# A graph layer's second layer norm, moved from VectorE to ScalarE

### What does this kernel compute?

```python
x = layernorm(x + relu(attention(x, adj) + bias))      # softmax over the neighbours, per head
x = layernorm(x + (adj @ x) / clip(sum(adj, 2), 1))    # layernorm: (x - mean) / sqrt(var + 1e-5)
```

### What does the change do?

`finish` now only subtracts and takes the negative mean. In the next period ScalarE squares each tile with the mean as bias and the sum accumulated (`last_deviation`), takes the root, and, after VectorE made a scale and a bias of it (`last_scale`), normalises each tile (`last_normalise`). The first norm centres in `u` in place of `uc`, and the residual is loaded into the tile of gathered rows once these are read, in place of `uc`; the store of the output comes later in the queue, with the load of x behind it. On VectorE keys of group 3 are taken ahead of `list_states`, the split comes ahead of the dense branch, and the first aggregated pair is read ahead of `row_scores`, the return one-hots later.

```diff
-        residual = uc
+        centred = uc
...
+        residual = [gathered[p][:, :, :].rearrange("p a c -> p (a c)")[:, 0:T * F].rearrange("p (t f) -> p t f", t=T)
+                    for p in range(2)]
...
             def load_residual(b):
 
-                sp.wait_ge(y_stored, Y0 + 48 * b.j)
-                row_dmas(sp, x, b.j, residual, False, residual_loaded)
+                sp.wait_ge(gathered_read, ATTEND0 + b.j + 1)
+                row_dmas(sp, x, b.j, residual[b.p], False, residual_loaded)
...
                 if next_b:
                     load_adj(next_b, range(4 + EARLY, T))
-                if b.j:
-                    store_y(batches[b.j - 1])
                 load_residual(b)
                 if after_next:
                     load_adj(after_next, range(4))
+                if b.j:
+                    store_y(batches[b.j - 1])
+                if after_next:
                     load_x(after_next)
                     write_table(after_next)
...
             def gather_rows(b):
                 pool.wait_ge(table_written[b.p], 48 * (b.r + 1))
-                pool.wait_ge(gathered_read, ATTEND0 + b.j - 1)
+                pool.wait_ge(residual_added, ATTEND0 + b.j - 1)
...
+            def last_deviation(b):
+                act.wait_ge(mean_ready, b.j + 1)
+                for t in range(T):
+                    last = act.activation(sq[:, t, :], centred[:, t, :], ACT.Square, bias=last_stat[:, 0, t:t + 1],
+                                          accum_out=last_stat[:, 1, t:t + 1])
+                last.then_inc(last_squared, 1)
+                act.wait_ge(last_squared, b.j + 1)
+                act.activation(last_stat[:, 2, :], last_stat[:, 1, :], ACT.Sqrt, bias=eps[:, :], scale=1.0 / F
+                               ).then_inc(last_std_ready, 1)
+
+            def last_normalise(b):
+                act.wait_ge(scale_ready, b.j + 1)
+                for t in range(T):
+                    last = act.activation(y[:, t, :], centred[:, t, :], ACT.Identity, scale=last_stat[:, 3, t:t + 1],
+                                          bias=last_stat[:, 4, t:t + 1])
+                last.then_inc(y_ready, 1)
...
                 exponentials(b)
                 if next_b:
                     copy_adjT(next_b, range(EARLY + 3, T))
+                if b.j:
+                    last_deviation(batches[b.j - 1])
                 copy_returned(b)
                 factors(b)
+                if b.j:
+                    last_normalise(batches[b.j - 1])
                 if next_b:
                     copy_forward(next_b)
...
-                root(2 * b.j + 2)
...
-                a = s(dve.tensor_tensor(u, x1[:, :, :], messages, ALU.subtract))
-                s.after(a)
-                normalise(s, 2 * b.j + 2)
-                dve.tensor_tensor(y, y, over_features(stat[:, 3, :]), ALU.mult).then_inc(y_ready, 1)
+                dve.wait_ge(y_stored, Y0 + 48 * b.j)
+                a = s(dve.tensor_tensor(centred, x1[:, :, :], messages, ALU.subtract))
+                s.after(a)
+                a = s(dve.tensor_reduce(last_stat[:, 0, :], centred, X, ALU.add))
+                s.after(a)
+                dve.tensor_scalar(last_stat[:, 0, :], last_stat[:, 0, :], -1.0 / F, None, ALU.mult
+                                  ).then_inc(mean_ready, 1)
+
+            def last_scale(b):
+                s = Steps(dve, last_step, b.j)
+                dve.wait_ge(last_std_ready, b.j + 1)
+                s.after(s(dve.reciprocal(last_stat[:, 3, :], last_stat[:, 2, :])))
+                dve.tensor_tensor(last_stat[:, 4, :], last_stat[:, 0, :], last_stat[:, 3, :], ALU.mult
+                                  ).then_inc(scale_ready, 1)
...
                 attend = attend_lists(b)
+                if next_b:
+                    take_keys(next_b, (3,))
                 list_states(b, attend)
                 row_states(b, attend)
                 if next_b:
-                    take_keys(next_b, (3, 4))
+                    take_keys(next_b, (4,))
                 finish_states(b, attend)
...
+                if b.j:
+                    last_scale(batches[b.j - 1])
                 merge = merge_tops(b)
...
-                dense(b)
                 agg = Steps(dve, agg_step, STEPS_AGG * b.j)
                 split(b)
+                dense(b)
                 agg.after(agg(dve.reciprocal(inv_degree[:, :], degree[b.p][:, :])))
                 if next_b:
-                    return_onehots(next_b)
                     extract_quarters(next_b, quarters)
+                aggregate(b, (0,))
                 if next_b:
                     row_scores(next_b)
-                aggregate(b, range(0, 3))
+                aggregate(b, (1, 2))
+                if next_b:
+                    return_onehots(next_b)
```

More of the change, by code:

```diff
@@ L29 @@
 STEPS_KEYS, STEPS_KINDS, STEPS_RANK, STEPS_Q, STEPS_ATTEND, STEPS_MERGE, STEPS_AGG = (
-    6, 14, 4, 5, 18, 18, 8)
+    6, 14, 4, 5, 18, 18, 3)
 STEPS_SPAN, STEPS_DRANK, STEPS_LONG, STEPS_LIST = (
@@ L156, in gat_resnorm_kernel @@
         stat = sb("stat", [P, 4, T])
+        last_stat = sb("last_stat", [P, 5, T])
+        eps = sb("eps", [P, 1])
         x1_parts = sb("x1_parts", [P, T, 3, F])
@@ L283, in gat_resnorm_kernel @@
             sem("returned_ps_ready"), sem("returned_ready"), sem("factor_in_ready"), sem("factor_ready"))
-        residual_loaded = sem("residual_loaded")
+        residual_loaded, residual_added = sem("residual_loaded"), sem("residual_added")
         var_ready, std_ready = sem("var_ready"), sem("std_ready")
+        mean_ready, last_squared, last_std_ready, last_step, scale_ready = (
+            sem("mean_ready"), sem("last_squared"), sem("last_std_ready"), sem("last_step"), sem("scale_ready"))
+        d_parts_step, d_parts_ready = sem("d_parts_step"), sem("d_parts_ready")
         split_step, parts_ready = sem("split_step"), sem("parts_ready")
@@ L321, in gat_resnorm_kernel @@
         KEY_BANK = (2, 2, 2, 0, 1, 2)
-        starts = ((agg_ps_ready, AGG0), (agg_read, AGG0), (gathered_read, ATTEND0), (parts_ready, ATTEND0),
+        starts = ((agg_ps_ready, AGG0), (agg_read, AGG0), (gathered_read, ATTEND0), (residual_added, ATTEND0), (parts_ready, ATTEND0),
                   (d_out_ready, LONG0), (d_scores_read, LONG0), (weightsT_by_act, LONG0),
@@ L453, in _ @@
                 sp.dma_start(table[p][0:1, :], w_all[F:F + 1, OTHER:SELF]).then_inc(dram_init, 16)
-            sp.wait_ge(cleared, 5)
+            sp.wait_ge(cleared, 4)
             sp.dma_start(dense_x1_dram.rearrange("(p a) f -> p (a f)", p=P),
@@ L508, in _ @@
             pool.memset(sq, 0.0).then_inc(cleared, 1)
-            pool.memset(residual, 0.0).then_inc(cleared, 1)
             pool.memset(gathered[0][:, :, :], 0.0).then_inc(cleared, 1)
@@ L570, in _ @@
             pool.wait_ge(dram_init, 48)
-            pool.wait_ge(cleared, 5)
+            pool.wait_ge(cleared, 4)
             gather_rows(batch0)
@@ L802, in dense @@
                     alone(pe)
-                    pe.wait_ge(d_merged_step, 2 * before + 2)
+                    pe.wait_ge(d_parts_ready, before + 1)
                     alone(pe)
@@ L901, in copy_forward, with root @@
                 act.copy(proj[b.p][:, Q0, SELF:ID + 1], quarter_ps).then_inc(quarter_ready, 1)
-            def root(n):
-                act.wait_ge(var_ready, n)
+            def root(b):
+                act.wait_ge(var_ready, b.j + 1)
                 act.activation(stat[:, 2, :], stat[:, 1, :], ACT.Sqrt).then_inc(std_ready, 1)
+            def last_deviation(b):
[13 more added lines that the diff above has]
+                last.then_inc(y_ready, 1)
             def dense_tile(b, q):
@@ L926, in dense_tile, with prepare_dense @@
                 act.activation(d_stat[:, 2:3], d_stat[:, 1:2], ACT.Sqrt).then_inc(d_std, 1)
-            def prepare_dense(d):
+            def prepare_dense(b, d):
+                act.wait_ge(y_stored, Y0 + 48 * b.j)
                 for c in range(3):
@@ L944, in dense @@
                     first, end, before = load_span(act, b)
-                    prepare_dense(before)
+                    prepare_dense(b, before)
                     with act.Fori(first, end) as q:
@@ L961, in period @@
                     copy_proj(after_next, range(0, 3))
-                root(2 * b.j + 1)
+                root(b)
                 if after_next:
@@ L986, in _ @@
             pipeline(period)
+            last_deviation(batches[-1])
+            last_normalise(batches[-1])
         @block.vector
@@ L1010, in _ @@
             dve.memset(zero_row[:, :], 0.0)
+            dve.memset(eps[:, :], EPS)
             dve.memset(span[:, :], 0.0)
@@ L1314, in merge_sums, with normalise @@
                 dve.wait_ge(residual_loaded, 48 * (b.j + 1))
-                a = s(dve.scalar_tensor_tensor(u, u, 0.0, residual, ALU.max, ALU.add))
+                a = s(dve.scalar_tensor_tensor(u, u, 0.0, residual[b.p], ALU.max, ALU.add))
```

(26 more changed lines are left out.)

### What does the profiler show before the change?

One profiled execution on the slowest core, in us unless ns is written; L12 is line 12 of the kernel. 1 busy time (PEld: TensorE's weight loads), 2 busy tenths in 40 slices (PEclk: granted clock), 3 DMA queues, 4 the chain that ended last, 5 costly groups with the idle time before them and its releaser, 6 DMA issues.

```text
span 664.1 us, 13364 instructions
## 1 busy us (share of the span) xinstructions
PE 412.9 (62%) x5170; PEld 389.4 (59%) x5170; DVE 454.7 (68%) x1154; ACT 233.7 (35%) x345; POOL 391.9 (59%) x368
## 2 busy tenths in 40 slices
PE   0784754569567676679556956777566955280253
PEld 0674743568557675569546956667556954270252
DVE  8313613886688758884888578865888488859544
ACT  0263432234443345146413534334514651121111
POOL 8047777477727772777557772777187755770000
PEclk9989886788887797579768888779757976696667
DMA  5299398729971798559863997288745871222001
GB/s 165 95 320 335 91 278 211 240 70 248 251 258 41 199 274 210 146 147 223 241 217 88 239 247 250 53 223 245 227 122 147 227 217 29 56 44 51 3 0 24
DMA packets 75650, 112.11 MB, mean 169 GB/s; under 512 B 45796, under 2 KB 57798, under 8 KB 75558
## 3 DMA queue, kind: packets, MB, share of 16 engines
q1 hardware_dynamic: 64550, 87.85, 41.3%
q0 software_dynamic: 11008, 23.05, 18.8%
HBM read 101.26 MB, written 9.61 MB: 167 GB/s over the span
## 4 chain that ended last, share of the span: by engine, by line
DVE 37%; PE 35%; issue 11%; ACT 8%; DMA 7%; DVEq 1%; SPq 0%; ACTq 0%
PE mid L813 15%; DMA adj_in<-in_adj_dram 7%; PE mid L639 6%; PE ring L620 5%; ACT adjT L881 5%; DVE work L1328 2%; DVE work L1330 2%; DVE stat L1332 2%; PE misc L674 2%; DVE stat L1324 2%; DVE work L1305 2%; PE misc L677 2%; DVE onehot_g L1115 2%; DVE prod L1187 2%; PE mid L608 2%
## 5 line engine op out<-in xcount | busy, mean ns | idle before, releaser
L516 POOL DMA_INDIRECT gathered<-table,index x192 | 222.2, 1157 | 154.1 <-DVE index L1044 102.6
L881 ACT CAST adjT<-ring 128x1536 fp8e4<-128x1536 bf16 x96 | 133.2, 1404 | 92.0 <-PE ring L620 46.1
L813 PE MATMUL mid<-x_parts,adjT 128*128 128x192 bf16 (+3 forms) x1152 | 119.5, 266 | 36.9 <-DVE x_parts L1348 34.7
L813 PEld LDWEIGHTS mid<-x_parts,adjT 128*128 128x128 fp8e4 (+3 forms) x1152 | 109.1, 106 | 41.1 <-DVE x_parts L1348 36.1
L639 PE MATMUL mid<-key_mat,adjT 128*128 128x128 f16 (+1 forms) x1248 | 95.4, 234 | 51.2 <-ACT adjT L881 50.4
L516 POOL DMA_INDIRECT gathered<-table,list_index x96 | 105.8, 1102 | 29.2 <-issue 27.1
L620 PE MATMUL ring<-ident_bf,adj_in 128*128 128x128 bf16 (+3 forms) x1152 | 88.9, 235 | 45.0 <-DMA adj_in<-in_adj_dram 22.6
L639 PEld LDWEIGHTS mid<-key_mat,adjT 128*128 128x128 fp8e4 (+1 forms) x1248 | 83.1, 105 | 55.6 <-issue 42.7
L620 PEld LDWEIGHTS ring<-ident_bf,adj_in 128*128 128x128 bf16 (+3 forms) x1152 | 80.7, 110 | 49.4 <-DMA adj_in<-in_adj_dram 24.9
L1356 DVE TENSOR_REDUCE prod<-mid 128x128 f32<-128x384 f32 x48 | 26.0, 554 | 68.9 <-PE mid L813 68.9
L1055 DVE MAX8 keys<-mid 128x8 f32<-128x252 f32 x96 | 36.1, 417 | 53.8 <-PE mid L639 53.2
(11 more groups left out here) (194 smaller groups left out, 689.6 us busy)
## 6 DMA issues: line engine op xcount, KB each, us to landing
adj_in<-in_adj_dram SPq DMA_DIRECT2D x88, 750.0 KB
table<-proj SPq DMA_DIRECT2D x8, 704.0 KB
adj_in<-in_adj_dram SPq DMA_DIRECT2D x8, 468.8 KB
gathered<-table,index POOLq DMA_INDIRECT x192
x_in<-in_x_dram SPq DMA_DIRECT2D x8, 352.0 KB
work<-in_x_dram SPq DMA_DIRECT2D x8, 352.0 KB
out_dram<-work SPq DMA_DIRECT2D x8, 352.0 KB
gathered<-table,list_index POOLq DMA_INDIRECT x96
```

What stands on the lines that cost most here:

```text
L516: pool.indirect_dma_start(dst, None, src, bass.IndirectOffsetOnAxis(ap=index, axis=0), bounds_check=last, oob_is_err=False).then_inc(semap ...
L813: last = pe.matmul(mid[0:ROWS[t], g % 2, 256 * (t % 2):256 * (t % 2) + 3 * F], adjT[b.p][0:ROWS[c], c, P * t:P * t + ROWS[t]], x1_upper[0: ...
L881: act.copy(adjT[b.p][:, :, P * t:P * t + ROWS[t]], ring[:, t % 2, :, 0:ROWS[t]], saturate=False).then_inc(adjT_ready, 1)
```

### What were the times without the change?

| | before |
|---|---|
| median time | 668.08 us |
| profiled execution: time / span | 665.87 us / 664.1 us |
| TensorE matmul busy | 412.9 us (62%) |
| VectorE busy | 454.7 us (68%) |
| ScalarE busy | 233.7 us (35%) |
| GpSimd busy | 391.9 us (59%) |
| chain that ended last: VectorE / TensorE / issue / ScalarE / DMA | 37% / 35% / 11% / 8% / 7% |

### Did it help?

The kernel now needs 3.9% less time.

The changed kernel took 641.83 us (median of four, 639.81 to 644.38), the kernel before 668.10 us beside it: a ratio of 0.961 with a 95% interval of 0.957 to 0.964, so 26.3 us less. The profiled execution took 639.81 us, its span is 638.1 us.

What follows compares the result with a forecast made beforehand. VectorE was taken to bound the kernel nearly alone. 4.56 + 1.05 + about 1.2 less about 0.9 gives 5.9 us a period, 35 to 41 us over six to seven, less 5 us at the end: 635 us, between 621 and 653.

Steps and rivals of the forecast that it cites:

- the load of x behind the output's store: DMA queue: the load of x now queues behind the output's store and should be just hidden, at no charge.
- the removal on VectorE: Second half of the last norm, from centring to attention start, leaves VectorE: 4.56 us saved a period.
- VectorE carrying the path nearly alone: Steady period of about 72 us: VectorE sets the time, except TensorE's aggregation and short ScalarE turns between batch and attention.
- The moves on VectorE: Earlier keys fill the 1.05 us exponentials wait; earlier split saves 1.62 us idle, counted as about 1.2 us a period.
- ScalarE's new work: Per period on ScalarE: deviations about 5 us, normalising 3.5 us, two table loads of 1.28 us each; most deviation fits idle time.
- The root's load: Square root's table load on ScalarE runs into the copy of the returned states, charged 0.5 to 1.5 us.
- The end: Last batch has nothing to overlap: about 10 us of ScalarE work replace 4.56 us, a loss of 5 us.
- The strongest way to the other side: Accumulating squares at 1 us, not 0.4, delay the returned states' copy some 8 us a period: near 688 us; slower 0.05.

### Why was the prediction right in direction and too large in size?

The forecast was 635 us with a range of 621 to 653 us; the kernel took 641.8 us, 26.3 us less than before in place of 33 us. That it lies inside the range is in part luck. The stretches of VectorE's timeline that became shorter gave 55 us, where the forecast had summed 35 to 41 us, and this made up for most of a loss of 24.7 us that the forecast did not have.

**The main cause of the gain.** Ahead of each attention the second norm's second half went from VectorE, and ScalarE no longer stood in wait for its variance in front of the adjacency copies. The stretch from the second norm's subtraction to the weighting of the lists went from 13.1 to 7.7 us in a middle period; over the whole kernel it gave 34.3 us, the split and aggregation 10.2 us, the way to the returned states 9.2 us. The norm on ScalarE alone, without VectorE's other moves and with x loaded in time, gained 34.8 us.

**The step that failed: the load of x behind the output's store "should be just hidden".** It was not. The store waits for ScalarE's normalising (issued at 336.28 us in a middle period), the load of x stands behind it, TensorE's projection waited 3.15 us for x, ScalarE's copies of the projection came late, and the first norm's square root stands behind these copies in ScalarE's order, so that VectorE waited 3.88 us. Over the kernel the stretch with this wait, from the returned states to the first norm's scaling, grew by 24.7 us. With x late the projection also ran at TensorE's lower clock: in four of the six batches that are projected inside a period its matmuls took 7.95 us in place of 4.14 us. How much of the loss was the wait and how much the clock stays open. With only the load of x put ahead of the store the kernel took 628.9 us, about 11 us less than the change, and the waits for the root fell from 24.9 to 6.5 us. The forecast had added up the removal on VectorE and the load on ScalarE, and had looked for room on those two engines; the transfer that the new order delayed had its own way back to VectorE.

**VectorE carrying the path nearly alone** was too simple a reading. With the second norm left on VectorE and only its square root moved behind two adjacency copies on ScalarE, the kernel gained 11.3 us. Before, the 6.63 us in which ScalarE stood in wait made its adjacency copies late, and with them the table load for the exponentials and TensorE's extraction; with the root moved the exponentials came 0.9 us earlier. The return of the states, at a granted clock of 0.50 in every middle batch before, ran at 0.62 to 1.00; that the earlier extraction is the reason was not shown by itself.

**The moves on VectorE** (keys taken ahead of the list states, the split ahead of the dense branch, the return one-hots later), forecast at 1.05 and about 1.2 us a period, were worth 20.0 us when done alone, which is more than those two terms over six to seven periods, and about 11 us in the change. They do not add to the norm: with the norm on ScalarE and x in time they brought 2 us, within the noise. One reason is that the forecast counted the 1.05 us on a wait that the freed ScalarE shortens by itself: with the norm on ScalarE and without the moves, VectorE waits 0.41 us for the exponentials in every period. The other is the gathers. With the norm on ScalarE, x in time and the moves, VectorE waits 21.2 us for gathered list rows, 12.4 us of it at the start; without the moves it waits 13.4 us, 11.8 us of it at the start. Part of what the moves save is given back there, by these two traces; a kernel with faster gathers was not tried.

**ScalarE's new work** was priced nearly right. The forecast had about 5 us for the squares with their sums and 3.5 us for the normalising; both loops took 3.98 us for twelve tiles in the chain. The two further table loads were 1.28 us each. The root's load did run into the copy of the returned states: in a middle period TensorE had ended the first half of the return by 326.55 us, and its copy began at 327.98 us, 1.4 us later, within the 0.5 to 1.5 us charged. From the end of the last sum (326.46 us) to the start of the root (327.77 us) are 1.31 us in all, the table load included. The page "ScalarE: Activation LUTs" of the Trainium skill, under "What ACT_TABLE_LOAD costs", has about 1283 ns for the load and 1380 ns for a drain, 2.66 us for a switch. Here the load agrees, and no such drain is to be seen; the measurement decides.

**The end** came as forecast in size: from the last second norm to the end the kernel went from 10.2 to 14.6 us, a loss of 4.4 us where 5 us were forecast.

**The strongest way to the other side**, a square with its sum at 1 us, did not happen: they follow each other every 0.33 us.

### What carries over to other kernels?

When work is moved to another engine, follow what waits for its result into the queues: here a store that became ready later held the load behind it, and the load's consumers were on the path (24.7 us lost in their stretch), although VectorE was busy for only 67% of the span and ScalarE for 50%. Look also for an engine that stands in wait for a small operation with other engines' work queued behind it; moving that one operation back was worth 11.3 us here without any work saved. Gains read off one path do not add once the path has gone elsewhere: one and the same set of moves was worth 20, 11 and 2 us in three versions of this kernel.

### What did the runs show of the hardware that was not expected?

A late transfer came with a second cost beside its wait, at TensorE's clock. Busy times by stretch (the columns are the stretch, its length, busy time and number for matmul, weight load, VectorE, ScalarE and GpSimd, then the granted clock, the DMA share and GB/s), the projection of the kernel before and then two projections of the changed kernel, the first of them with the idle stretch ahead of it:

```profile
425.00:429.00 4.00, 4.00 (x30) 3.80 (x30) 3.72 (x13) 2.98 (x7) 2.82 (x3) 1.00 0.19 34
```

```profile
340.00:343.00 3.00, 0.03 (x1) 0.04 (x2) 2.68 (x11) 0.07 (x1) 0.23 (x1) 0.50 0.28 61
343.00:349.00 6.00, 6.00 (x31) 5.60 (x32) 3.21 (x5) 3.45 (x7) 4.76 (x5) 0.70 0.25 65
...
413.00:421.00 8.00, 8.00 (x26) 7.47 (x24) 2.79 (x5) 4.49 (x9) 6.22 (x6) 0.50 0.27 59
```

In the kernel before the projection followed other matmuls and ran at the full granted clock of 2.4 GHz; its 24 matmuls took 4.14 us. In the changed kernel it came after an idle wait for x and ran in part or wholly at 1.2 GHz: 4.64 us in the first of these periods, 7.95 us in the second. Of the six projections inside the periods all six took 4.14 us before, and four took 7.95 us after the change; with x loaded ahead of the store it was one. The load of x, 352 KB, also took quite different times to be issued: in middle periods 3.28 us behind the store in the changed kernel and 8.12 us right behind four adjacency tiles, where it was early enough all the same.
